# A layer norm moved into the next layer's software pipeline, two chunks ahead, with a reordered expert routing

## The chip, the cores and the metric

One Trainium2 chip; the program runs on 1 of its cores. The metric is device time in microseconds (us) of one execution, median of the runs. The engines are named PE (TensorE), DVE (VectorE), ACT (ScalarE), POOL (GpSimd) and SP (SyncE, which issues most DMAs).

## The reference, cut to what matters

A network of four blocks on 32 images of 16x16 tokens with 64 channels. The change sits behind and before the third block's experts, which choose two experts for each image from the mean of its tokens:

```
t = t + L2_attn(ln(t))
u = ln(t)                                   # "a3", kept in A
logits = mean over tokens of u @ Wr + br    # one row per image
rw = softmax(softmax(logits) * scale); top_w, top_i = top_k(rw, 2); top_w = softmax(top_w)
out = sum over the 2 experts of top_w * (gelu(u @ W1 + b1) @ W2 + b2)
t = t + ln(out + u) * gamma + beta          # "l3" is this norm, its result is x4
h = ln(t) + linear_attention(rmsnorm(ln(t), n1)); t = t + h + rmsnorm(h, n2)
t = t + token_experts(ln(t))                # 2 of 8 experts for each token
```

A norm over the 64 channels is computed with matmuls: one with the matrix "centre" subtracts the mean, ACT squares, one with the matrix "mean" gives the variance, ACT takes Ln and then Exp with scale -0.5, and DVE multiplies the centred values by the result.

## The kernel before

Activations lie as 128 partitions (two halves of the images, 64 channels each) by 4096 columns, cut into NCH = 8 chunks of 512 columns. PSUM is eight banks of 128x512 fp32, used whole. Every engine runs its own instruction list in order; the lists are written out by hand, and semaphores tie them (`when(step, n)`: the n-th time of a step; `chunk(op, c)`: the same for the last pipeline).

The order of the work around the change:

- Norm "a3" of all chunks (`ln_tensor`, `ln_scalar`, `ln_vector`, lines 308 to 338), then eight reductions for the image means (L989), then the routing: small softmaxes and a top-2 on 16 partitions. PE meanwhile runs 16 selections (L1910) that gather each half of the images, paced by ACT's copies (L1508). Then PE spreads the chosen experts over the partitions (L1915, L1916, step "r3_chosen"), and DVE copies them out (L1067, L1068), selects the bias `b1sel` (L1070, L1071) and turns the choice into digits of an integer (L1072 to L1081), `expert2` (L1082), which PE loads into registers to address the expert weights.
- The middle experts, an image at a time: PE (L1956), ACT's gelu (L1529), DVE's fp16 cast (L1118), POOL's remainder (L674), PE (L1933), DVE's mix (L1103, L1107), whose last step is `y3_kept`.
- Norm "l3" of all eight chunks by the same helpers, on banks 0 to 6; DVE scales it (L1126), adds it to X with gamma (L1128) and adds beta (L1131), which gives `x4_ready`. Then DVE sets up constants (L1132 to L1139).
- The last attention layer is a software pipeline over chunks: `for k in range(NCH + 3)` in every engine's list. Step k works on four chunks at once: "a4" and "n4" of chunk k (norms; PE L1982 and L1975, DVE L1143 and L1147), keys, values and queries of chunk k-1, the attention and "m4" of chunk k-2, and "a5", the token routing and the slot indices of chunk k-3 (PE L2048, DVE L1204 to L1266). Bank 0 holds a4's centred values, bank 1 its variances and n4's mean squares, banks 2 and 3 keys, values and queries, 4 and 5 the attention, 6 and 7 chunk k-3. The second slot index of a chunk (L1254, step `index5_1`) is what POOL waits for: it then sends the chunk's rows to DRAM by 16 indirect DMAs (L692), in four groups of four.
- When all 128 of these have landed, the experts of the last layer run, a tile of 512 slots at a time.

Of the kernel before, what the change touches and what calls it, by code (L numbers as in the profile page):

```python
# [7 lines left out]
ALU = mybir.AluOpType  # L8
# [57 lines left out]
    "ln_centred": [("a2_cen", 8), ("a3_cen", 8), ("l3_cen", 8)],  # L66
    "ln_variance": [("a2_var", 8), ("a3_var", 8), ("l3_var", 8)],
    "act_first": [("bias_relu", 1), ("q_sq", 8), ("k_sq", 8), ("r_ready", 8), ("xi_kept", 8), ("a2_sq", 8),
                  ("k2_sq", 8), ("k2_fourth", 8), ("k2_ln", 1), ("k2_rs", 1), ("q2_sq", 8), ("t2_kept", 8),
                  ("a3_sq", 8), ("l3_sq", 8)],  # L70
    "act_second": [("bias_exp", 1), ("qscale", 1), ("g0_sd", 1), ("q_len", 8), ("k_len", 8), ("g1_sd", 1),
                   ("bn_sd", 1), ("a2_ln", 8), ("q2_ln", 8), ("a3_ln", 8), ("sm1_exp", 1), ("sm2_exp", 1),
                   ("sm3_exp", 1), ("l3_ln", 8)],
    "act_rstd": [("a2_rstd", 8), ("q2_rs", 8), ("a3_rstd", 8), ("l3_rstd", 8)],
# [10 lines left out]
}  # L85
PLACE = {}
for _group, _steps in STEPS.items():
# [9 lines left out]
CHUNKS = {  # L97
    "pe_normed": ["a4_cen", "a4_var", "n4_ms"],
# [15 lines left out]
def network(nc, xw_d, xi_d, mats_d, vecs_d, feats_d, cw1_d, wmask_d, taps_d, wexp_d,  # L114
            w1l2_d, w2l2_d, w1l3_d, w3l3_d, w2l3_d, out_d, slots_d, results_d):
    with ExitStack() as ctx:
# [218 lines left out]
        def ln_vector(dve, t, dst):  # L335
            for c in range(NCH):
                dve.wait_ge(*when(t + "_rstd", c + 1))
                nc.vector.tensor_tensor(ch(dst, c), bank[c % 4][:, :], ch(T2, c), ALU.mult).then_inc(S(t), 1)

# [144 lines left out]
        CAPACITY = float(-(-B * N * 5 // 4 // E))  # L484

# [269 lines left out]
        def _(dve):  # L755
# [326 lines left out]
            nc.vector.tensor_copy(expert2[:, :], number).then_inc(S("expert2"), 1)  # L1082

# [40 lines left out]
            for c in range(NCH):  # L1124
                dve.wait_ge(*when("l3_rstd", c + 1))
                nc.vector.tensor_tensor(ch(T3, c), bank[c % 4][:, :], ch(T2, c), ALU.mult).then_inc(S("l3"), 1)  # L1126
                dve.wait_ge(*when("l3", c + 1))
                nc.vector.scalar_tensor_tensor(ch(X, c), ch(T3, c), vec("ga3"), ch(X, c), ALU.mult, ALU.add) \  # L1128
                    .then_inc(S("x4_part"), 1)
                dve.wait_ge(*when("x4_part", c + 1))  # L1130
                nc.vector.tensor_scalar(ch(X, c), ch(X, c), vec("be3"), None, ALU.add).then_inc(S("x4_ready"), 1)  # L1131
# [138 lines left out]

            for k in range(NCH + 3):
# [30 lines left out]
                if within(k):  # L1302
                    n4_vector(k)

# [74 lines left out]
        def _(act):  # L1379
# [206 lines left out]

            act.preload_act_table_set("natural_log_exp_and_others")
            for k in range(NCH + 3):
# [766 lines left out]
```

## Time and profile before

| | us |
|---|---|
| median of 3 runs | 1174.51 (1173.66 to 1178.11) |
| the profiled execution's own time | 1172.98 |
| its span, first to last instruction | 1171.2 |
| PE busy | 941.2 (80%) |
| DVE busy | 812.3 (69%) |
| POOL busy | 689.6 (59%) |
| ACT busy | 679.4 (58%) |

The busy shares are means over stages with different limits; none of them says what a stage waits for. The granted clock of PE was 0.907 of full speed over the whole span. In the rows further on a time is the start in us from the span's start, followed by the length, and the bracket at a row's end is the idle time of that engine before the row and what ended it.

### The profile page before, as it was taken

How to read it: one execution, taken by the hardware profiler on the slowest of the kernel's cores; microseconds unless marked ns; L12 is line 12 of the kernel's file. 1: busy time of each engine (PE TensorE's matmuls, PEld its weight loads, DVE VectorE, ACT ScalarE, POOL GpSimd, SP SyncE). 2: the span in 40 equal slices, each digit the busy share in tenths (PEclk: the TensorE clock that was granted, in tenths of full speed). 3: DMA queues.
4: the chain of work that ended last, by engine and by line, in shares of the span. 5: the costliest groups of instructions: out<-in, count | busy, mean ns of one | idle time of the engine just before them, and what ended most of it. 6: DMA issues, size and time to landing. Idle time of an engine off the chain costs nothing.

```text
span 1171.2 us, 21579 instructions
## 1 busy us (share of the span) xinstructions
PE 941.2 (80%) x6752; PEld 569.3 (49%) x6752; DVE 812.3 (69%) x1680; ACT 679.4 (58%) x1223; POOL 689.6 (59%) x787
## 2 busy tenths in 40 slices
PE   5949999969997879578788876106999999999950
PEld 3435555533446726144355543104676767676730
DVE  7985766668866623677848888404888888888848
ACT  1815555545454185745766564005888888888850
POOL 2925555533777500367604777772777777777766
PEclk9969999989999699689899998557999999999985
DMA  5000000010004200000200000100111111111105
GB/s 211 1 1 1 2 2 1 1 69 0 1 15 119 60 1 0 1 1 2 76 4 15 27 25 27 63 25 26 30 36 31 36 31 36 31 36 32 36 27 206
DMA packets 24322, 39.38 MB, mean 34 GB/s; under 512 B 6212, under 2 KB 14168, under 8 KB 23960
## 3 DMA queue, kind: packets, MB, share of 16 engines
q1 hardware_dynamic: 15128, 28.62, 7.5%
q0 software_dynamic: 9088, 9.39, 2.6%
q8 instruction: 61, 1.00, 0.4%
q14 instruction: 45, 0.37, 0.1%
HBM read 24.52 MB, written 13.47 MB: 32 GB/s over the span
## 4 chain that ended last, share of the span: by engine, by line
PE 33%; POOL 32%; issue 15%; DVE 13%; ACT 5%; DMA 1%; POOLq 0%; SPq 0%; DVEq 0%; ACTq 0%
POOL results L715 11%; POOL slots L692 11%; POOL stage L727 7%; PE bank L1725 6%; PE bank L1736 2%; POOL stage L674 2%; PE bank L1727 2%; PE bank L1801 2%; PE bank L1750 2%; PE bank L1814 1%; DVE T L813 1%; PE bank L1849 1%; PE bank L1753 1%; DVE big L824 1%; ACT T L326 1%
## 5 line engine op out<-in xcount | busy, mean ns | idle before, releaser
L2168 PE MATMUL bank<-stage,big 128*114 128x512 f16 x936 | 243.7, 383 | 1.2 <-ACT stage L1625 1.0
L1343 DVE TENSOR_TENSOR T<-bank,T 114x512 f32<-114x512 f32 x234 | 161.6, 691 | 113.1 <-ACT T L1648 112.3
L715 POOL DMA_INDIRECT results<-stage,small x156 | 153.1, 982 | 37.6 <-issue 35.9
L692 POOL DMA_INDIRECT slots<-T,index x128 | 124.5, 973 | 79.7 <-DVE index L1254 41.4
L1648 ACT ACTIVATE T<-bank 114x512 f32<-114x512 f32 x234 | 139.7, 597 | 40.8 <-PE bank L2168 40.6
L2148 PEld LDWEIGHTS bank<-l2w,stage 114*128 114x128 f16 x1872 | 120.8, 97 | 56.0 <-issue 17.4
L1631 ACT ACTIVATE stage<-T 114x512 f16<-114x512 f32 x234 | 145.5, 622 | 0.2 <-DVE T L1343 0.2
L2148 PE MATMUL bank<-l2w,stage 114*128 x1872 | 143.5, 219 | 2.2 <-POOL stage L727 1.2
L2168 PEld LDWEIGHTS bank<-stage,big 128*114 x936 | 108.3, 131 | 46.7 <-issue 9.4
L727 POOL TENSOR_TENSOR stage<-T,stage 114x512 f16<-114x512 f32 x78 | 90.1, 1155 | 50.3 <-ACT stage L1631 50.2
L1353 DVE TENSOR_TENSOR stage<-T,stage 114x512 f16<-114x512 f32 x156 | 106.6, 683 | 0.0
L1408 ACT ACTIVATE stage<-stage 128x512 f32<-128x512 f32 x64 | 40.3, 630 | 95.5 <-DVE stage L842 95.5
L838 DVE TENSOR_REDUCE small<-bank 128x8 f32<-128x512 f32 x64 | 44.3, 692 | 56.1 <-PE bank L1727 56.1
L611 POOL TENSOR_TENSOR stage<-T,vecs 128x128 f32<-128x128 f32 x64 | 26.5, 413 | 93.9 <-PE bank L1727 93.9
L1725 PE MATMUL bank<-stage 128*128 128x512 f32 x128 | 73.6, 657 | 0.0
L615 POOL TENSOR_TENSOR stage<-T,small 128x512 f32<-128x512 f32 x64 | 67.6, 1056 | 0.0
L633 POOL TENSOR_TENSOR stage<-stage 128x512 f16<-128x512 f32 x40 | 46.1, 1159 | 35.6 <-ACT stage L1460 34.6
L674 POOL TENSOR_TENSOR stage<-stage 128x256 f16<-128x256 f32 x64 | 43.9, 701 | 30.3 <-DVE stage L1118 30.3
L2137 PE MATMUL bank<-ident,stage 128*128 128x128 f16 x156 | 15.4, 221 | 56.9 <-DMA stage<-slots 56.9
L1625 ACT ACTIVATE stage<-bank 128x512 f16<-128x512 f32 x39 | 23.0, 589 | 58.8 <-PE bank L2137 58.8
L667 POOL TENSOR_TENSOR T<-A,T 128x512 f16<-128x512 f32 x8 | 8.9, 1151 | 79.9 <-ACT T L1504 79.9
L909 DVE TENSOR_TENSOR stage<-bank,big 128x512 f32<-128x512 f32 x72 | 46.9, 688 | 8.8 <-PE bank L1814 6.5
(385 smaller groups left out, 2031.1 us busy)
## 6 DMA issues: line engine op xcount, KB each, us to landing
stage<-slots SPq DMA_DIRECT2D x39, 130.0 KB, 2.1
stage<-in_w1l SPq DMA_DIRECT2D x8, 342.0 KB
stage<-in_w3l SPq DMA_DIRECT2D x8, 342.0 KB
results<-stage,small POOLq DMA_INDIRECT x156, 2.2
T<-in_xw SPq DMA_DIRECT2D x4, 512.0 KB, 5.9
X<-in_xi SPq DMA_DIRECT2D x1, 2048.0 KB, 13.9
slots<-T,index POOLq DMA_INDIRECT x128, 2.2
A<-results SPq DMA_DIRECT2D x4, 512.0 KB, 6.8
```

The lines of the kernel that those rows point to most:

```text
L615: nc.gpsimd.tensor_tensor(KX[s].rearrange("p (h k) -> p h k", h=HEADS), T2[:, bass.ds(n * WT, WT)].unsqueeze(1).broadcast_to([P, HEADS, WT ...
L674: nc.gpsimd.tensor_tensor(HID_LO[n % 4], HID[n % 4], HID_HI[n % 4], ALU.subtract).then_inc(S("low3"), 1)
L692: pool.indirect_dma_start(slots_d, bass.IndirectOffsetOnAxis(ap=index[:, k, n:n + 1], axis=0), rows5[:, n * RW:(n + 1) * RW], None).then_i ...
L715: pool.indirect_dma_start(results_d, bass.IndirectOffsetOnAxis(ap=IDS[t % 4][:, i:i + 1], axis=0), Y5[t % 2][:, i, :], None).then_inc(S(f" ...
L727: nc.gpsimd.tensor_tensor(LO5[k % 3], H5[k % 3], HI5[k % 3], ALU.subtract).then_inc(S("low5_pool"), 1)
L1343: nc.vector.tensor_tensor(H5[q], bank[3 + q][0:HB, :], S5[q], ALU.mult).then_inc(S("hid5"), 1)
L1353: nc.vector.tensor_tensor(LO5[q], H5[q], HI5[q], ALU.subtract).then_inc(S("low5"), 1)
L1631: nc.scalar.activation(HI5[q], H5[q], ACT.Copy).then_inc(S("high5"), 1)
L1648: nc.scalar.activation(S5[q], bank[q][0:HB, :], ACT.Silu).then_inc(S("silu5"), 1)
L1725: nc.tensor.matmul(bank[s][:, :], QB[s], KX[s], start=True, stop=False)
L2148: mm = nc.tensor.matmul(bank[6 + s][:, i * 128:(i + 1) * 128], H[:, i * 128:(i + 1) * 128], downs[:, bass.ds(w, 2 * C)], start=(k == 0 and ...
L2168: mm = nc.tensor.matmul(bank[q + 3 * (v // 2)][0:HB, :], big16[:, bass.ds(e * (4 * HID3) + (v * HID3 + k * HB), HB)], XT[s], start=(v % 2 ...
```

## The change

Four edits, in every engine's list that they touch:

1. The image mean of chunk c-1 is reduced right behind the norm a3 of chunk c, not behind all eight.
2. The digits of the experts are computed first, straight from PSUM; `b1sel` and the gates follow behind `expert2`. ACT's first gelu now waits for `b1sel`, and PE's first writes to banks 2 and 3 wait for the reads of them. The copy of the choice to SBUF (L1068) is dropped.
3. PE spreads the chosen experts behind the 12th of the 16 selections, not behind the last.
4. The norm l3 leaves its loop over all chunks. Chunks 0 and 1 are normed before the last pipeline; step k then norms chunk k+2. In the pipeline it uses banks 0 and 1, the same as a4, n4 and their variances, so a4's centring of chunk k+1 waits until DVE has read chunk k+2's l3 from bank 0. DVE's constants now stand ahead of l3.

```diff
-            ln_vector(dve, "a3", A)
-            for c in range(NCH):
+            def image_means(c):
                 dve.wait_ge(*when("a3", c + 1))
                 nc.vector.tensor_reduce(xmean[:, 2 * c:2 * c + 2], ch(A, c).rearrange("p (b n) -> p b n", n=N),
                                         AX, ALU.add).then_inc(S("r3_mean"), 1)
+            ln_vector(dve, "a3", A, image_means)
...
             dve.wait_ge(*when("r3_chosen", 2))
-            g2 = bank[2][:, 256:320].rearrange("p (b h k) -> p b h k", h=2, k=2)
-            for h in range(2):
...
-            link(nc.vector.tensor_copy(hot2, bank[3][:, :]))
-            link(nc.vector.tensor_tensor(hotx3, hot3, vec("b1_0", E).unsqueeze(1).broadcast_to([P, 64, E]), ALU.mult))
-            link(nc.vector.tensor_reduce(b1sel, hotx3, AX, ALU.add))
+            link(nc.vector.tensor_tensor(hotx3[0:1], chosen3[0:1],
...
             nc.vector.tensor_copy(expert2[:, :], number).then_inc(S("expert2"), 1)
+            dve.wait_ge(*when("expert2", 1))
+            link(nc.vector.tensor_tensor(hotx3, chosen3, vec("b1_0", E).unsqueeze(1).broadcast_to([P, 64, E]), ALU.mult))
+            nc.vector.tensor_reduce(b1sel, hotx3, AX, ALU.add).then_inc(S("b1sel"), 1)
+            g2 = bank[2][:, 256:320].rearrange("p (b h k) -> p b h k", h=2, k=2)
+            for h in range(2):
+                q = slice(64 * h, 64 * h + 64)
+                gate = nc.vector.tensor_copy(gate2[q].rearrange("p (b k) -> p b k", k=2), g2[q, :, h, :])
+            gate.then_inc(S("gates_kept"), 1)
...
+            def l3_vector(c):
+                dve.wait_ge(*chunk("l3_rstd", c))
+                nc.vector.tensor_tensor(ch(T3, c), bank[l3_bank(c)][:, :], T2P[c], ALU.mult).then_inc(S4("l3"), 1)
...
+            l3_vector(0)
+            l3_vector(1)
             for k in range(NCH + 3):
...
                 if within(k):
                     n4_vector(k)
+                if within(k + 2):
+                    l3_vector(k + 2)
...
-            act.wait_ge(*when("expert2", 1))
+            act.wait_ge(*when("b1sel", 1))
             steps2(act, image_scalar, 0)
-            ln_scalar(act, "l3", "eps5")
...
+                if within(k + 2):
+                    squared("l3_sq", "l3_cen", k + 2, bank[0][:, :])
                 if within(k):
                     logged("n4_ln", "n4_ms", k, bank[1][:, :], "eps6")
                     rooted("n4_rstd", "n4_ln", k)
                 if within(k - 1):
                     q4_exp(k - 1)
+                if within(k + 2):
+                    l3_logged(k + 2)
...
+                if n == 11:
+                    pe.wait_ge(*when("r3_hot", 6))
...
-            ln_tensor(pe, "l3", T1, "y3_kept", lambda c: 2 * (c + 1), left=HALF)
+            def l3_centre(c):
+                pe.wait_ge(*when("y3_kept", 2 * (c + 1)))
+                if c >= 2:
+                    pe.wait_ge(*chunk("a4", c - 2))
...
+            def l3_variance(c):
+                if c >= 2:
+                    pe.wait_ge(*chunk("n4_ln", c - 2))
...
             def a4_centre(c):
-                pe.wait_ge(*when("x4_ready", c + 1))
-                pe.wait_ge(*when("l3", min(NCH, c + 5)))
+                pe.wait_ge(*chunk("x4_ready", c))
                 if c:
                     pe.wait_ge(*chunk("a4", c - 1))
+                    pe.wait_ge(*chunk("l3", min(c + 1, NCH - 1)))
...
                 if within(k - 1):
                     q4_projected(k - 1)
+                if within(k + 2):
+                    l3_centre(k + 2)
                 if within(k):
                     mean4("n4_ms", "n4_sq", k, bank[1][:, :])
                 if within(k - 1):
                     kv4_summed(k - 1)
+                if within(k + 2):
+                    l3_variance(k + 2)
                 if within(k - 3):
                     counted5(k - 3)
```

with

```python
def l3_bank(c):
    return 2 if c == 1 else 0
```

The order of instructions at three places. First PE at the turn from step 3 to step 4 of the last pipeline, from the query projection of step 3 on. Before (L2012 is that projection, L1975 a variance or mean square, L2018 the key-value sums, L2081 and L2083 the count of chunk 0, L1982 the centring of a4 for chunk 4, L2048 that of a5 for chunk 1):

```order
L2012 MATMUL bank<-T,mats 128x512
L1975 MATMUL bank<-T,mats 128x512
L2018 MATMUL bank<-KSS,T 128x129 x4
L2081 MATMUL bank<-small,rows 128x64
L2083 MATMUL bank<-small,rows 128x64
L2083 MATMUL bank<-small,rows 128x56
```

and now (L2052 the projection, L2010 the centring of l3 for chunk 5, L2004 a mean square or variance):

```order
L2052 MATMUL bank<-T,mats 128x512
L2010 MATMUL bank<-T,mats 128x512
L2004 MATMUL bank<-T,mats 128x512
L2058 MATMUL bank<-KSS,T 128x129 x4
L2004 MATMUL bank<-T,mats 128x512
L2123 MATMUL bank<-small,rows 128x64
L2125 MATMUL bank<-small,rows 128x64
```

Two matmuls have come in: the centring of l3 ahead of n4's mean square, and its variance ahead of the count. Behind the count stand L1982 and L2048 before, and L2023 and L2090 now, in the same order.

Second, DVE at the same turn. Before (L1147 is n4 of chunk 3, the last row of step 3; L1204 is a5 of chunk 1):

```order
L1165 SCALAR_TENSOR_TENSOR T<-bank,T 128x512
L1180 TENSOR_TENSOR KVS<-bank,mats 128x256
L1147 SCALAR_TENSOR_TENSOR T<-T,vecs,A 128x512
L1204 TENSOR_TENSOR A<-bank,T 128x512
L1187 TENSOR_TENSOR T<-bank,T 128x512
```

and now (L1162 is n4, L1140 the reading of l3 of chunk 5 from bank 0, L1142 and L1145 its two additions, L1219 a5):

```order
L1180 SCALAR_TENSOR_TENSOR T<-bank,T 128x512
L1195 TENSOR_TENSOR KVS<-bank,mats 128x256
L1162 SCALAR_TENSOR_TENSOR T<-T,vecs,A 128x512
L1140 TENSOR_TENSOR T<-bank,T 128x512
L1142 SCALAR_TENSOR_TENSOR X<-T,vecs,X 128x512
L1145 TENSOR_SCALAR X<-X,vecs 128x512
L1219 TENSOR_TENSOR A<-bank,T 128x512
```

The three instructions of l3 are the last of the step, behind n4.

Third, DVE between the choice of the experts and the first cast, before (L1067 copies the gates, L1068 the choice, L1070 and L1071 make the bias, L1072 is the first of the digits):

```order
L1067 COPY small<-bank 64x32 x2
L1068 COPY T<-bank 128x512
L1070 TENSOR_TENSOR T<-T,vecs 128x512
L1071 TENSOR_REDUCE small<-T 128x64
L1072 TENSOR_TENSOR T<-T,vecs 1x512
L1074 TENSOR_REDUCE small<-T 1x64
```

and now (L1077 is the first of the digits, L1087 the integer, L1089 and L1090 the bias, L1094 the gates):

```order
L1077 TENSOR_TENSOR T<-bank,vecs 1x512
L1079 TENSOR_REDUCE small<-T 1x64
L1080 TENSOR_SCALAR small<-small 1x64
L1084 COPY T<-small 1x8
L1086 SCALAR_TENSOR_TENSOR T<-T,small 1x8 x7
L1087 CAST expert<-T 1x8
L1089 TENSOR_TENSOR T<-bank,vecs 128x512
L1090 TENSOR_REDUCE small<-T 128x64
L1094 COPY small<-bank 64x32 x2
L1098 COPY small<-bank 128x256
```

The digits come first, and the bias and the gates stand behind the integer.

## Rows read from the trace of the kernel before

**Rows 1.** Page, part 4: shares of the chain by line.
```profile
POOL results L715 11%; POOL slots L692 11%; POOL stage L727 7%; PE bank L1725 6%; PE bank L1736 2%; POOL stage L674 2%; PE bank L1727 2%; PE bank L1801 2%; PE bank L1750 2%; PE bank L1814 1%; DVE T L813 1%; PE bank L1849 1%; PE bank L1753 1%; DVE big L824 1%; ACT T L326 1%
```

**Rows 2.** Timeline of POOL, 627 to 794 us; start, length, engine, line, idle before.
```profile
627.49 1.16 POOL L692 DMA_INDIRECT slots<-T,index  x1 [41.41 <-DVE index L1254]
...
648.62 0.96 POOL L692 DMA_INDIRECT slots<-T,index  x1 [0.30 <-issue]
...
793.23 0.95 POOL L692 DMA_INDIRECT slots<-T,index  x1 [0.30 <-issue]
```

**Rows 3.** Timeline of DVE: second slot index of chunks 0, 1 and 2.
```profile
626.35 0.17 DVE L1254 CAST index<-small 128x8 uint32<-128x8 f32 x1
...
643.74 0.17 DVE L1254 CAST index<-small 128x8 uint32<-128x8 f32 x1
...
662.56 0.17 DVE L1254 CAST index<-small 128x8 uint32<-128x8 f32 x1
```

**Rows 4.** Timeline of PE and DVE, steps 2 and 3 of the last pipeline.
```profile
596.09 1.02 PE L1982 MATMUL bank<-X,mats 128*128 128x512 f32 x2
...
608.23 1.02 PE L1982 MATMUL bank<-X,mats 128*128 128x512 f32 x2
...
613.62 0.69 DVE L1204 TENSOR_TENSOR A<-bank,T 128x512 f32<-128x512 f32 x1 [2.49 <-ACT T L1546]
```

**Rows 5.** Timeline of PE and DVE across the turn from step 3 to 4.
```profile
623.26 1.10 PE L1982 MATMUL bank<-X,mats 128*128 128x512 f32 x2
...
629.35 0.74 DVE L1147 SCALAR_TENSOR_TENSOR T<-T,vecs,A 128x512 f32<-128x512 f32 x1
...
630.01 0.68 DVE L1204 TENSOR_TENSOR A<-bank,T 128x512 f32<-128x512 f32 x1
```

**Rows 6.** Timeline of PE in a late step, at the low clock.
```profile
728.40 2.08 PE L2048 MATMUL bank<-X,mats 128*128 128x512 f32 x2 [3.37 <-DVE X L1200]
```

**Rows 7.** Windows; PE busy, PEld, DVE, ACT, POOL, PEclk, DMA share, GB/s.
```profile
576.00:579.00 3.00, 0.51 (x2) 0.30 (x2) 2.89 (x5) 2.31 (x3) 2.02 (x3) 1.00 0.17 57
579.00:589.00 10.00, 4.80 (x6) 1.18 (x4) 5.62 (x15) 3.54 (x6) 4.29 (x6) 0.50 0.40 128
590.00:602.00 12.00, 9.79 (x50) 6.74 (x48) 5.50 (x10) 7.31 (x13) 0.00 (x0) 1.00 0.00 1
```

**Rows 8.** Timeline of the norm behind the middle experts, chunk 0, and after.
```profile
560.45 1.88 PE L308 MATMUL bank<-T,mats 128*128 128x512 f32 x4
...
562.28 1.10 PE L301 MATMUL bank<-T,mats 128*128 128x512 f32 x2
...
563.42 0.69 ACT L324 ACTIVATE T<-bank,vecs 128x512 f32<-128x512 f32 x1 [0.45 <-PE bank L301]
...
564.79 0.69 DVE L1126 TENSOR_TENSOR T<-bank,T 128x512 f32<-128x512 f32 x1 [2.66 <-ACT T L326]
...
566.31 0.61 DVE L1131 TENSOR_SCALAR X<-X,vecs 128x512 f32<-128x512 f32 x1
...
583.50 0.68 DVE L1143 TENSOR_TENSOR A<-bank,T 128x512 f32<-128x512 f32 x1
```

**Rows 9.** Timeline of the routing between attention and middle experts.
```profile
476.40 4.83 DVE L989 TENSOR_REDUCE small<-A 128x2 f32<-128x512 f32 x8
476.52 4.26 ACT L1504 ACTIVATE T<-A 128x512 f16<-128x512 f32 x8 [0.76 <-DVE A L338]
...
482.89 0.21 ACT L1512 ACTIVATE route<-route 16x16 f32<-16x16 f32 x1 [2.11 <-DVE route L1016]
...
495.18 0.41 DVE L1067 COPY small<-bank 64x32 f32<-64x32 f32 x2 [1.12 <-PE bank L1916]
...
497.80 0.68 DVE L1072 TENSOR_TENSOR T<-T,vecs 1x512 f32<-1x512 f32 x1
...
500.99 0.16 DVE L1082 CAST expert<-T 1x8 int32<-1x8 f32 x1
...
503.63 0.61 DVE L1118 CAST stage<-stage 128x256 f16<-128x256 f32 x2 [1.20 <-ACT stage L1529]
```

More of the change, by code:

```diff
@@ L1123, in _ @@
             steps2(dve, image_vector, 1)
[L1124 to L1127, printed above, removed]
+            def l3_vector(c):
+                dve.wait_ge(*chunk("l3_rstd", c))
+                nc.vector.tensor_tensor(ch(T3, c), bank[l3_bank(c)][:, :], T2P[c], ALU.mult).then_inc(S4("l3"), 1)
+                dve.wait_ge(*chunk("l3", c))
                 nc.vector.scalar_tensor_tensor(ch(X, c), ch(T3, c), vec("ga3"), ch(X, c), ALU.mult, ALU.add) \
-                    .then_inc(S("x4_part"), 1)
-                dve.wait_ge(*when("x4_part", c + 1))
-                nc.vector.tensor_scalar(ch(X, c), ch(X, c), vec("be3"), None, ALU.add).then_inc(S("x4_ready"), 1)
+                    .then_inc(S4("x4_part"), 1)
+                dve.wait_ge(*chunk("x4_part", c))
+                nc.vector.tensor_scalar(ch(X, c), ch(X, c), vec("be3"), None, ALU.add).then_inc(S4("x4_ready"), 1)
             nc.vector.tensor_copy(before16, mat("before")).then_inc(S("counting"), 1)
@@ L1585, in within, with l3_logged @@
                 return 0 <= c < NCH
+            def l3_logged(c):
+                logged("l3_ln", "l3_var", c, bank[l3_bank(c) + 1][:, :], "eps5")
+                rooted("l3_rstd", "l3_ln", c)
             act.preload_act_table_set("natural_log_exp_and_others")
+            for c in range(2):
+                squared("l3_sq", "l3_cen", c, bank[l3_bank(c)][:, :])
+                l3_logged(c)
             for k in range(NCH + 3):
@@ L1912, in _ @@
                 mm.then_inc(S("xs2_sel"), 1)
-            pe.wait_ge(*when("r3_hot", 6))
-            ones = vec("one")[0:HALF, :].broadcast_to([HALF, 128])
-            nc.tensor.matmul(bank[3][:, :], ones, odiag, start=True, stop=True).then_inc(S("r3_chosen"), 1)
-            nc.tensor.matmul(bank[2][:, 256:320], ones, kdiag, start=True, stop=True).then_inc(S("r3_chosen"), 1)
+                if n == 11:
+                    pe.wait_ge(*when("r3_hot", 6))
+                    ones = vec("one")[0:HALF, :].broadcast_to([HALF, 128])
+                    nc.tensor.matmul(bank[3][:, :], ones, odiag, start=True, stop=True).then_inc(S("r3_chosen"), 1)
+                    nc.tensor.matmul(bank[2][:, 256:320], ones, kdiag, start=True, stop=True).then_inc(S("r3_chosen"), 1)
             pe.wait_ge(*when("r3_diag", 1))
@@ L1986, in a4_variance @@
                     pe.wait_ge(*chunk("n4_ln", c - 1))
-                else:
-                    pe.wait_ge(*when("l3", 6))
+                    pe.wait_ge(*chunk("l3_ln", min(c + 1, NCH - 1)))
                 mean4("a4_var", "a4_sq", c, bank[1][:, :])
@@ L2001, in k4_projected @@
                 else:
-                    pe.wait_ge(*when("l3", NCH))
+                    pe.wait_ge(*chunk("l3", 1))
                 projected4("k4_proj", bank[2], c, "wk4")
@@ L2032, in den4_summed @@
                     pe.wait_ge(*chunk("h4", c - 1))
+                else:
+                    pe.wait_ge(*when("y3_kept", HALF))
                 attended4("den4", KSR, bank[4], c)
@@ L2089, in within @@
                 return 0 <= c < NCH
+            for c in range(2):
+                l3_centre(c)
+                l3_variance(c)
             for k in range(NCH + 3):
```

30 lines of the change are left out of this document (20 added, 10 removed), and 4 rows, old and new, of the table STEPS.

## The prediction

> **What bounds the kernel now.** I read the page's chain of waits first, then the timeline of POOL, and from there back to what lets POOL start. The chain gives POOL's row sends (L692) 11% of the span [rows 1]. In the timeline they stand without a pause: the first starts at 627.49, the 128th at 793.23 [rows 2]. That is 165.7 us for 127 steps, 1.305 us a send, 20.9 us for a chunk of 16; the first chunk took 21.1. Before the first send POOL had been idle for 41 us, for one DVE instruction: the slot index of chunk 0. So two things set the end of this stage: **when index 0 is made** (626.35) and **whether each later index is there** when POOL gets to it. Index 1 came 17.4 us after index 0 and index 2 another 18.8 us later [rows 3]. POOL was the bound, with 3.5 us to spare for index 1. Everything behind the sends follows them unchanged, so a microsecond at the first send, or in a pause between sends, is a microsecond at the end.
>
> **The routing (edits 1 to 3).** The eight mean reductions take 4.83 us behind the last norm; with six of them in DVE's gaps two are left, 3.6 us less [rows 9]. Not all of that counts: the first softmax's Exp on ACT ran at 482.89, but ACT first makes eight fp16 copies behind the norm, 4.26 us from 476.52 on, so it moves by about 2.0 us, and ACT's casts hold the third softmax in the same way: 1.7 us. Moving r3_chosen ahead of four selections only keeps PE from being the next to hold it; I cost it at nothing. The digits started at 497.80 behind a wait that ended at 495.18; the copies and bias steps between them, 2.6 us, go behind the integer [rows 9]. The integer comes 4.3 us earlier, at 496.7 for 500.99. But bias, gates, gates2 and the two b2 steps, some 3.3 us, now stand between it and DVE's first cast, which comes at about 500.2 where it was 503.63: 3.4 us earlier. I take **-3.8 us**, between the two, with -2 to -5 as ends. POOL's weight splitting and SP's loads for it start with the last y3_kept and shift with it; they ended 40 us before the sends.
>
> **The norm, up to index 0.** Before, a pass over one chunk from its centring to DVE's scaling took 4.34 us: centring at 560.45, variance 562.28, Ln 563.42, DVE 564.79 [rows 8]. x4 of chunk 0 was complete at 566.9, but a4 of chunk 0 was scaled only at 583.50, behind l3 of all chunks and DVE's constants. Now a4's centring starts at 567.0, its scaling at 571.3: 12.2 us gained, with the constants run while DVE waits for l3. This is given back, because l3 of chunk k+2 lies in bank 0: a4's centring of chunk k+1 cannot start before DVE's read of l3, and that read is the last but two of DVE's step, behind n4. By hops from rows 8 (1.14 from variance to Ln, 1.37 from Ln to DVE, some 0.7 for any instruction and its signal to the next engine) step 0 is: scaled 571.3, l3's centring 572.0, n4's mean square 0.86 later, its Ln at 574.0, l3's variance at 574.7, DVE's l3 at 577.3, next centring 578.0. Step 1, with its three projections behind each other on PE, comes to about 13 us: centring of chunk 2 at 591, 5.1 us ahead of 596.09 [rows 4]. At the next turn I have a row for the loss: a centring at 608.23 led to a5 at 613.62, 5.39 us, when nothing covered it [rows 4]. The centring moves from 608.23 to behind n4 and l3, about 612.7 by the old clock of that step: 4.4 us lost. Step 3 loses 0.7 at the count, which stands behind l3's variance. Sum: -5.1 + 4.4 + 0.7, **0 us**. All that is with PE at 2.4 GHz.
>
> It won't hold all the time. After the last busy stretch PE had a pause, did 0.51 us of work between 576 and 579, and the granted clock fell to 0.50 for 579 to 589; back at steady work (9.8 of 12 us busy) it was 1.00 [rows 7]. Step 0 now has some 4.3 us of PE work in 11 us, and before each centring of steps 1 to 3 PE waits 2.4 to 2.7 us. At 1.2 GHz an fp32 matmul of 512 columns (two passes, x2 in the row) took 2.08 us [rows 6], at 2.4 GHz 1.02 [rows 4]: 1.06 us more for each one on the path. Steps 0 to 3 have some fourteen of them on their path; nine at the low clock, +9, is the upper end, and none, 0, the lower. I take **+5**: the row nearest is that of 579 to 589, the same place in the program, with a like mix of pauses.
>
> The Trainium skill, TensorE: Matmul & The Clock Gate, under Loop structure matters more than you think, says that a DVE copy out of PSUM between groups of matmuls does not break the engine's warmth; by it this term would be 0. Rows 7 show the clock falling at such a place, and the row decides.
>
> **The norm, index to index.** This is the term that decides. Before, PE issued a4's centring for chunk 4 at 623.26, six microseconds before DVE ended step 3 with n4 at 629.35, so that a5 of chunk 1 followed at once, at 630.01 [rows 5]. DVE did not wait there. Now PE can't start that centring, and a5's behind it in its queue, before DVE's l3: n4 0.66, l3 0.7, then 5.39 from centring to a5: 6.8 where it was 0.66. **Each step from 4 to 6 grows by 6.1 us**, to 23.5 us, more than POOL's 20.9. DVE's two additions (1.4 us) hide in its new wait. On top of that PE has been idle for six microseconds before each such centring, so that two or three matmuls run at the low clock (1.06 us each [rows 4, 6]): +2.4. That makes 25.9. POOL, which needed index 1 21.1 us after index 0, waits 4.8 us for it, and 5.0 for index 2 and index 3. Step 7 has no l3, and a4's centring waits for nothing new. Sum **+14.8 us**; without any loss of clock 2.4 + 2.6 + 2.6 = 7.6; with the low clock for the whole path of the step (2.1 us more on each) 21.
>
> Total: -3.8 + 0 + 5 + 14.8 = **+16 us** on the profiled execution's 1172.98, 1189. The median of the runs stood 1.5 us above that execution, so I forecast **1190.5** for the median.
>
> The Trainium skill, Perfetto Trace Analysis, under Matmuls, says that independent groups of matmuls should rotate through different PSUM banks so that the evacuation of one overlaps the next. l3 of chunk k+2 and a4 of chunk k+1 are independent and share bank 0; the trace agrees so far as the old order, with separate banks, had that overlap [rows 5].
>
> **The rivals.** (a) *The clock stays up.* PE's pauses are short of those at 576 to 584, and steps of attention keep it busy. Then -3.8 + 0 + 7.6 = +4, 1178: no change that can be measured. For it: the row of 590 to 602; against: the pause before the centring grows to six microseconds. Chance 0.2. (b) *The early start wins.* The one mechanism: a4 of chunk 0 starts 12.2 us earlier, and the turn between steps costs less than POOL's spare time of 3.5 us for a chunk, since instructions off the path take up the rest. The point is an index-to-index time of 20.9 us. Then POOL never waits, the end moves by -3.8 - 12.2 = -16 us at most, 1158, less what steps 1 to 3 lose. For it: index followed index by 17.4 us, 3.5 less than a chunk's sends [rows 2, 3]. Against: DVE stands idle for PE and PE for DVE at this turn, one behind the other. Chance 0.12. (c) *Low clock throughout* the pipeline: -3.8 + 9 + 21 = +26, 1200. For it: the row of 579 to 589. Chance 0.12. (d) That edits 1 to 3 don't move the experts at all, since the first image runs at the low clock anyway, is worth 3.8 us and lies within the range.
>
> **How the numbers follow.** My own case has 0.56. 0.5% of 1174.5, 5.9 us, is about what a measurement of this kernel can tell from no change. Faster than 1168.6 is case (b) alone: 0.12. Between 1168.6 and 1180.4 lie (a) and a little of the rest: 0.22. Slower: 0.66. The range goes from 1172, somewhat under (a), to 1201, the end of (c).
>
> **What would show it.** In the changed kernel's profile: the integer for the experts about 4 us earlier; a4's first scaling about 12 + 4 us earlier, but the first send within a few us of 627.5 on either side; pauses of some 5 us in POOL's sends ahead of chunks 1, 2 and 3, each ended by DVE's index, and none later; PE idle for DVE's l3 (L1140) ahead of a4's centring (L2023), DVE idle for a5; indices 0 to 3 some 26 us apart, later ones 17 to 19. The forecast is wrong if POOL's sends stand without a pause, or if indices come closer than 21 us in steps 4 to 6.

## The result, and the profile after

| | us |
|---|---|
| before, median of 8 runs | 1174.93 (1173.66 to 1178.11) |
| after, median of 7 runs | 1188.55 (1185.87 to 1192.08) |
| after / before | 1.0117, 95% interval 1.0099 to 1.0135 |
| the profiled execution after, its span | 1189.97, 1186.8 |

The changed kernel is 1.2% **slower**, 13.6 us in the medians. In the two profiled executions its span is 15.6 us longer than before's, and the last row send comes 15.6 us later (808.82 against 793.23 [rows 2]): all of the loss is made by then. From that send to the end it is 378.0 us in both. The page's chain still ends in POOL's work, but the sends (now L702) hold 3% of it where they held 11% [rows 1], and a matmul of the norms (L2004) has come in with 3%. That is what a chain looks like when an engine that ran without a pause now waits for others:

```profile
POOL results L725 11%; POOL stage L737 7%; PE bank L1753 6%; POOL slots L702 3%; PE bank L2004 3%; PE bank L1764 2%; PE bank L1755 2%; PE bank L1829 2%; PE bank L1778 2%; PE bank L1962 1%; DVE T L823 1%; PE bank L1842 1%; PE bank L1987 1%; PE bank L1877 1%; PE bank L1781 1%
```

The timeline of POOL after: the first send, the three that had to wait, and the last (start, length, engine, line, and the idle time before, with what ended it).

```profile
631.91 1.16 POOL L702 DMA_INDIRECT slots<-T,index  x1 [50.99 <-DVE index L1269]
...
656.28 0.96 POOL L702 DMA_INDIRECT slots<-T,index  x1 [3.79 <-DVE index L1269]
...
682.12 0.95 POOL L702 DMA_INDIRECT slots<-T,index  x1 [5.22 <-DVE index L1269]
...
706.39 0.96 POOL L702 DMA_INDIRECT slots<-T,index  x1 [3.71 <-DVE index L1269]
```
```profile
808.82 0.96 POOL L702 DMA_INDIRECT slots<-T,index  x1 [0.30 <-issue]
```

Between sends 0.3 us is usual. Before, every send of [rows 2] had it; now the sends of chunks 1, 2 and 3 wait 3.79, 5.22 and 3.71 us for DVE's index, 11.8 us over the usual, and none waits later. The first send is 4.4 us later than 627.49. The sends ran 0.6 us closer elsewhere, and 4.4 + 11.8 - 0.6 is the 15.6.

The timeline of DVE after: the second slot index of chunks 0 and 1 (L1269 now).

```profile
630.77 0.17 DVE L1269 CAST index<-small 128x8 uint32<-128x8 f32 x1
...
655.33 0.17 DVE L1269 CAST index<-small 128x8 uint32<-128x8 f32 x1
```

The interval is 24.56 us; the next are 25.84, 24.27 and 17.22; before they were 17.39 and 18.82 [rows 3], then 17.44. A chunk's sends take 20.9. Three intervals have grown past that, by 7.2, 7.0 and 6.8 us.

The turn from step 3 to step 4 after, PE and DVE (L1162 is n4, L1140 the reading of l3 of chunk 5 from bank 0, L2023 the centring of a4 of chunk 4, L1219 a5 of chunk 1):

```profile
633.78 0.74 DVE L1162 SCALAR_TENSOR_TENSOR T<-T,vecs,A 128x512 f32<-128x512 f32 x1
634.44 0.69 DVE L1140 TENSOR_TENSOR T<-bank,T 128x512 f32<-128x512 f32 x1
...
635.27 2.05 PE L2023 MATMUL bank<-X,mats 128*128 128x512 f32 x2 [6.22 <-DVE T L1140]
...
641.96 0.69 DVE L1219 TENSOR_TENSOR A<-bank,T 128x512 f32<-128x512 f32 x1 [5.53 <-ACT T L1563]
```

Read it by the brackets. DVE ends n4, reads l3, and only then PE, idle for 6.22 us, starts the centring. At the low clock that takes 2.05 us for 1.10 [rows 5]. DVE in turn is idle for 5.53 us until a5. Before, a5 started 0.66 us after n4 [rows 5]; now 8.18.

The granted clock after, by windows (columns as in [rows 7]):

```profile
563.00:577.00 14.00, 8.40 (x10) 1.98 (x9) 4.65 (x6) 6.33 (x10) 7.95 (x12) 0.63 0.24 70
577.00:593.00 16.00, 11.35 (x37) 6.30 (x37) 7.50 (x13) 7.30 (x12) 2.32 (x3) 0.79 0.19 62
593.00:612.00 19.00, 15.14 (x49) 9.02 (x49) 9.73 (x17) 10.45 (x17) 0.00 (x0) 0.82 0.00 1
```
```profile
629.00:635.00 6.00, 0.05 (x3) 0.00 (x0) 5.40 (x20) 1.19 (x2) 2.47 (x3) 0.70 0.03 9
635.00:639.00 4.00, 3.73 (x6) 1.60 (x6) 1.36 (x3) 0.89 (x2) 3.09 (x4) 0.60 0.09 28
```

Before, the same three windows had 1.00, 0.68 and 1.00, and the next, to 630, is at 1.00 in both. The first two before:

```profile
563.00:577.00 14.00, 12.66 (x29) 5.05 (x27) 11.81 (x17) 13.31 (x23) 8.92 (x11) 1.00 0.23 67
577.00:593.00 16.00, 8.19 (x24) 3.71 (x24) 9.10 (x21) 7.29 (x12) 5.78 (x8) 0.68 0.27 88
```

With 0.50 as the low level (1.2 GHz) and 1.00 as the high one, 0.63 in 14 us is 10.4 us at the low clock; the three windows together have 24 us of it, and before 10. The low clock came back in the pause of each turn.

Step 0 after: l3 of chunk 0, the centring of a4 (L2023), its variance, a4 scaled (L1158), l3 of chunk 2 read.

```profile
560.54 0.69 DVE L1140 TENSOR_TENSOR T<-bank,T 128x512 f32<-128x512 f32 x1
...
562.72 1.74 PE L2023 MATMUL bank<-X,mats 128*128 128x512 f32 x2 [0.55 <-DVE X L1145]
...
565.14 2.07 PE L2004 MATMUL bank<-T,mats 128*128 128x512 f32 x2 [0.69 <-ACT T L1555]
...
568.63 0.69 DVE L1158 TENSOR_TENSOR A<-bank,T 128x512 f32<-128x512 f32 x1 [2.69 <-ACT T L1563]
...
576.54 0.69 DVE L1140 TENSOR_TENSOR T<-bank,T 128x512 f32<-128x512 f32 x1 [0.69 <-ACT T L1563]
```

a4 of chunk 0 is scaled 14.9 us earlier than in [rows 8]. Yet index 0 comes 4.4 us later. The variance has 2.07 us where it had 1.10 [rows 8].

The routing, rows of both kernels. Before: the last scaling of the norm a3, and the last y3_kept.

```profile
475.80 0.69 DVE L338 TENSOR_TENSOR A<-bank,T 128x512 f32<-128x512 f32 x1 [0.63 <-ACT T L326]
```
```profile
561.78 0.35 DVE L1107 TENSOR_SCALAR T<-stage,small 128x256 f32<-128x256 f32 x1
```

After: the same scaling, the integer (L1087), the first casts (L1131), the last y3_kept (L1120).

```profile
476.55 0.69 DVE L341 TENSOR_TENSOR A<-bank,T 128x512 f32<-128x512 f32 x1
```
```profile
497.74 0.16 DVE L1087 CAST expert<-T 1x8 int32<-1x8 f32 x1
...
501.09 1.19 DVE L1131 CAST stage<-stage 128x256 f16<-128x256 f32 x3
```
```profile
557.52 0.35 DVE L1120 TENSOR_SCALAR T<-stage,small 128x256 f32<-128x256 f32 x1
```

The execution after happened to be 0.75 us later already at that scaling, ahead of all edits but the first. So I count from it: the integer stands 21.2 us behind the scaling where it stood 25.2, the first cast 24.5 where it stood 27.8, and the end of the last y3_kept 81.3 where it stood 86.3: **5.0 us gained** in these two executions, 3.3 of them at the first cast. The other 1.7 lie within the experts, whose length differs from execution to execution: from the first cast to the last y3_kept it is 55.2 to 58.5 us (mean 57.0) in the nine kernels of this document that have edits 2 and 3, and 58.5 and 58.9 us in the two that don't. From the last y3_kept to index 0 it is 72.9 us (557.87 to 630.77) where it was 64.2 (562.13 to 626.35): **8.7 us lost**.

### The profile page after: what moved, and what is told of

Its sections match the earlier page's. It is cut to its first block, busy times and chain, and to the rows that moved or that the text cites. A ratio compares the mean times of both kernels' runs of the same rounds, so it can differ in the third digit from the quotient of the medians.

```text
span 1186.8 us, 21576 instructions
## 1 busy us (share of the span) xinstructions
PE 956.5 (81%) x6752; PEld 580.0 (49%) x6752; DVE 815.5 (69%) x1679; ACT 678.7 (57%) x1222; POOL 687.2 (58%) x787
## 3 DMA queue, kind: packets, MB, share of 16 engines
q0 software_dynamic: 9088, 9.39, 2.6%
## 4 chain that ended last, share of the span: by engine, by line
PE 39%; POOL 22%; DVE 18%; issue 12%; ACT 8%; DMA 1%; SPq 0%; POOLq 0%; DVEq 0%
POOL results L725 11%; POOL stage L737 7%; PE bank L1753 6%; POOL slots L702 3%; PE bank L2004 3%; PE bank L1764 2%; PE bank L1755 2%; PE bank L1829 2%; PE bank L1778 2%; PE bank L1962 1%; DVE T L823 1%; PE bank L1842 1%; PE bank L1987 1%; PE bank L1877 1%; PE bank L1781 1%
## 5 line engine op out<-in xcount | busy, mean ns | idle before, releaser
L702 POOL DMA_INDIRECT slots<-T,index x128 | 124.5, 973 | 101.1 <-DVE index L1269 63.7
L2004 PE MATMUL bank<-T,mats 128*128 128x512 f32 x80 | 49.0, 706 | 13.8 <-ACT T L1555 13.0
```

The lines of the kernel that those rows point to most:

```text
L702: pool.indirect_dma_start(slots_d, bass.IndirectOffsetOnAxis(ap=index[:, k, n:n + 1], axis=0), rows5[:, n * RW:(n + 1) * RW], None).then_i ...
L2004: nc.tensor.matmul(out, mat("mean"), T2P[c], start=True, stop=True).then_inc(S4(op), 1)
```

## The experiments

All are variants of the kernel after or before. "y3 to index" is the time from the end of the last y3_kept to index 0 in the profiled execution; "intervals" are those between indices 0, 1, 2 and 3; "pauses" those of POOL ahead of chunks 1, 2 and 3. They come from one execution of each kernel. The ratio compares a kernel with executions of before taken along with it, whose median moved between 1174.9 and 1175.8 us. So a difference between two medians of this table carries about 1 us beside its own scatter.

| kernel | median | ratio to before, 95% | y3 to index | intervals | pauses |
|---|---|---|---|---|---|
| before | 1174.9 | | 64.2 | 17.4 18.8 17.4 | none |
| after | 1188.6 | 1.0117 (1.0099 to 1.0135) | 72.9 | 24.6 25.8 24.3 | 3.8 5.2 3.7 |
| e1_routing | 1171.4 | 0.9965 (0.9952 to 0.9977) | 67.2 | 17.5 17.2 17.4 | none |
| e2_norm | 1194.1 | 1.0156 (1.0124 to 1.0187) | 71.8 | 24.7 25.8 24.3 | 3.8 5.2 3.7 |
| e3_read_early | 1177.7 | 1.0021 (1.0004 to 1.0037) | 71.3 | 21.2 19.7 20.8 | none |
| e4_fillers | 1184.1 | 1.0072 (1.0051 to 1.0094) | 72.5 | 23.2 23.1 22.5 | 2.2 2.3 1.7 |
| e5_fill_early | 1181.9 | 1.0051 (1.0032 to 1.0071) | 64.7 | 25.8 24.9 25.3 | 5.0 4.4 4.8 |
| e6_free_banks | 1166.8 | 0.9930 (0.9907 to 0.9953) | 60.8 | 17.4 17.2 17.4 | none |
| e7_means_last | 1173.3 | 0.9984 (0.9965 to 1.0003) | 67.0 | 17.3 17.7 17.4 | none |
| e8_pool_later | 1174.0 | 0.9998 (0.9980 to 1.0015) | 65.1 | 17.6 17.5 17.4 | none |
| e9_both | 1171.3 | 0.9969 (0.9957 to 0.9981) | 64.3 | 21.2 21.2 19.3 | none |

### Which part loses: e1_routing and e2_norm

Edits 1 to 3 alone, and edit 4 alone. The first takes the norm l3 back into one loop, in all three lists (from the kernel after; DVE's shown), the second takes the routing back:

```diff
-            l3_vector(0)
-            l3_vector(1)
...
+            for c in range(NCH):
+                dve.wait_ge(*when("l3_rstd", c + 1))
+                nc.vector.tensor_tensor(ch(T3, c), bank[c % 4][:, :], ch(T2, c), ALU.mult).then_inc(S("l3"), 1)
```

```diff
-            ln_vector(dve, "a3", A, image_means)
+            ln_vector(dve, "a3", A)
...
-            act.wait_ge(*when("b1sel", 1))
+            act.wait_ge(*when("expert2", 1))
```

> The routing edits alone (1 to 3), the norm behind the middle experts left as before. My theory (the loss is all in edit 4): the last y3_kept comes 4 to 5 us earlier and so does POOL's first send, the sends stand without a pause, 1170 us, ratio to before 0.995 to 0.997. Rival (the reordered routing costs in the experts' stage or later, so that it shares in the loss): 1175 or more.

> Edit 4 alone, the routing as before. My theory: the changed kernel plus what the routing gave, 1192 to 1194 us, POOL's pauses ahead of chunks 1 to 3 as in the changed kernel (3.5 to 5 us each). Rival (routing shares in the loss): 1188 or less.

By the ratios the routing alone is 0.35% faster, 4.1 us, and the norm alone 1.56% slower, 18.3 us, with the same three pauses as after to 0.03 us. The product of the two ratios is 1.0120, and the whole change has 1.0117. So the two parts are nearly independent, and the loss is edit 4's.

### The turn: e3_read_early

DVE reads l3 out of bank 0 ahead of the gates of the token routing instead of behind n4. The two additions stay where they were.

```diff
                 if within(k - 3):
                     index5(k - 3)
+                if within(k + 2):
+                    l3_read(k + 2)
+                if within(k - 3):
                     gates_of(k - 3)
...
                 if within(k + 2):
-                    l3_vector(k + 2)
+                    l3_added(k + 2)
```

> The changed kernel with one DVE instruction of l3 (the read of bank 0) moved ahead of the gates, the same work on every engine. Theory A (the turn is a chain: DVE's read of bank 0 holds PE's next centring): from step 3 on the read comes 3 to 3.5 us earlier, PE's pause falls from 6.2 to about 3 us, index follows index by 21 to 22 us, POOL's three pauses shrink to under 1.5 us each, 1177 to 1180 us. Rival W (steps are longer because each has 2 us of DVE work and 1.7 us of ACT and PE work more, whatever the order): time within 2 us of the changed kernel, 1187 to 1190, intervals of 24 to 26 us as before.

1177.7, and the pauses are gone altogether; the intervals of 19.7 to 21.2 us are about what the sends of a chunk take. The read now stands 0.2 us behind the index and not 3.7 (627.26 and 630.77 are the two indices). The timeline of PE and DVE at the turn from step 3 to 4 (L2032 is the centring of a4 here, L1168 n4, L1225 a5):

```profile
627.47 0.69 DVE L1140 TENSOR_TENSOR T<-bank,T 128x512 f32<-128x512 f32 x1
...
628.30 2.04 PE L2032 MATMUL bank<-X,mats 128*128 128x512 f32 x2 [2.77 <-DVE T L1140]
...
630.87 0.74 DVE L1168 SCALAR_TENSOR_TENSOR T<-T,vecs,A 128x512 f32<-128x512 f32 x1
...
635.08 0.69 DVE L1225 TENSOR_TENSOR A<-bank,T 128x512 f32<-128x512 f32 x1 [2.29 <-ACT T L1572]
```

PE waits 2.77 us in the place where it waited 6.22, n4 lies inside the new wait, and a5 follows n4 by 4.2 us instead of 8.2. Nothing else of the order was touched, so the position of that one read in DVE's list is the cause of the pauses. It is worth 10.8 of the 13.6 us. The steps are still longer than before's: from n4 to a5 it is 4.2, 2.7 and 4.2 us at the three turns where it was 0.66. That hardly costs anything, as the intervals stay at POOL's 20.9 or close to it.

### The clock in the turn, and ahead of it: e4_fillers and e5_fill_early

Both put matmuls of constants into PE's pauses; nobody reads their results, and they add work to the kernel after. e4 has six in each of the turns behind steps 3, 4 and 5:

```diff
                     counted5(k - 3)
+                if k in (3, 4, 5):
+                    pe.wait_ge(*chunk("l3_ln", k + 2))
+                    for _ in range(6):
+                        nc.tensor.matmul(bank[1][:, :], mat("mean"), ...)
```

> The changed kernel with six filler matmuls (fp32, 512 columns, on constants, into bank 1, whose result nobody reads) on PE behind the count of steps 3, 4 and 5, in the pause ahead of the next centring. Theory A (chain at the turn, the low clock is an addition to it): the clock stays at 2.4 GHz in the turns, each interval of indices falls by 2 to 3 us to 22.5 to 23.5, pauses of POOL 1.5 to 2.5 us, 1180 to 1183 us. Rival C (the low clock is most of the loss): intervals of 21 us or less, no pauses, 1177 or less. Rival W: no change.

e5 has one or two of them at three places of steps 0 to 2, on bank 6:

```diff
+            pe.wait_ge(*when("y3_kept", HALF))
             for k in range(NCH + 3):
                 if within(k):
                     a4_centre(k)
+                if k < 2:
+                    filler(1)
...
                     a4_variance(k)
+                if k < 1:
+                    filler(2)
...
                     l3_variance(k + 2)
+                if k < 3:
+                    filler(2)
```

> The changed kernel with filler matmuls (fp32, 512 columns, on constants, into bank 6, read by nobody) in PE's pauses of steps 0, 1 and 2 only. Asked is why index 0 comes 72.9 us after the last y3_kept in the changed kernel, where it took 64.2 before and I had worked out 64 at the full clock. Theory clock: steps 0 to 2 ran partly at 1.2 GHz; with fillers they stay at 2.4 GHz and index 0 comes 66 to 68 us after the last y3_kept, the pauses of POOL stay, 1183 to 1185 us. Theory order (my hand count left hops out): 71 us or more, 1187 to 1190 us.

The timeline of PE in e4 at the turn, and its windows:

```profile
630.30 5.42 PE L2177 MATMUL bank<-mats 128*128 128x512 f32 x12 [0.56 <-ACT T L1559]
...
635.96 1.10 PE L2023 MATMUL bank<-X,mats 128*128 128x512 f32 x2 [0.24 <-DVE T L1140]
```
```profile
629.00:635.00 6.00, 5.44 (x22) 2.51 (x21) 4.93 (x20) 1.84 (x4) 2.09 (x2) 1.00 0.02 6
635.00:639.00 4.00, 3.76 (x9) 1.27 (x8) 2.05 (x4) 1.20 (x2) 2.95 (x4) 1.00 0.08 25
```

1184.1, 4.4 us under the kernel after and 1 us above the time expected, with pauses of 1.7 to 2.3: the clock has a share of the pauses, and most of them is left when it is taken away. The centring takes 1.10 us for 2.05, and the clock stays at 1.00 where it had 0.70 and 0.60. From the start of n4 to that of a5 it is now 6.73, 6.74 and 6.75 us at the three turns; in the kernel after it is 8.18, 9.39 and 8.54, and before it was 0.66. So in a step **6.1 us are the turn itself and 2.0 the low clock** (1.4 to 2.7 at the three). That makes 8.1, while the intervals between indices grew by 7.0 on average. The rest is the stretch from a5 to the index: 13.4, 13.4 and 12.7 us after, 13.7, 15.2 and 13.8 before. The 15.2 is a loss of clock in that one execution of before (0.55 from 647 to 650 us, where e1, with the same code, has 13.6 us); against e1's 13.8, 13.6 and 13.7 the work behind the turn has become 0.5 us shorter on average.

The windows of e5:

```profile
563.00:577.00 14.00, 12.14 (x31) 4.75 (x30) 6.49 (x8) 6.83 (x12) 8.54 (x13) 1.00 0.25 70
577.00:593.00 16.00, 13.02 (x54) 7.86 (x54) 7.69 (x13) 9.37 (x16) 2.18 (x3) 1.00 0.19 64
593.00:612.00 19.00, 17.64 (x70) 10.26 (x69) 11.30 (x22) 13.19 (x23) 0.00 (x0) 1.00 0.00 0
```

With the clock at 1.00 all the way, y3 to index is 64.7 us, within 0.5 of before's 64.2 and 1.3 us under the 66 to 68 expected, and the kernel is 6.7 us faster than after although it does more. So the 8.2 us between 72.9 and 64.7 are the low clock's. The turns of steps 4 to 6, which e5 leaves alone, keep their pauses, 1.4 us longer in sum than after's; so the gain is 6.7 and not 8.

### Both remedies: e9_both

The edits of e3 and e5 together.

> The changed kernel with both remedies that leave the shared bank as it is: DVE's early read of l3 and the fillers in steps 0 to 2. If the loss has two parts that add (the turns from step 3 on, the low clock before index 0), index 0 comes 63 to 66 us after the last y3_kept, the sends have no pause, 1169 to 1172 us, level with the routing alone. If the parts overlap: 1174 or more.

e3 gained 10.8 us on after and e5 6.7; the sum would be 1171.1, and e9 has 1171.3. Its profiled execution, at 1178.5, is the slowest of its eight; it stood 5.8 us later than after's already at the last scaling of a3, ahead of both edits, and the table's columns for it count from behind that. Two causes that add up, in two places, account for the loss: with both taken away the changed kernel stands where the routing alone stands.

### The norm without a shared bank: e6_free_banks

In steps 0 and 1 banks 4 to 7 are idle, since the attention of the pipeline first comes in step 2 and chunk k-3 in step 3. This kernel norms l3 of chunks 2 to 4 in step 0 and of 5 to 7 in step 1, on those banks, so that a4's centring no longer waits for any l3.

```diff
         def l3_bank(c):
-            return 2 if c == 1 else 0
+            return 2 * c if c < 2 else 4 + 2 * (c % 2)
+
+        def joined(k, i):
+            c = 2 + 3 * k + i
+            return c if 0 <= k < 2 else None
...
                 if c:
                     pe.wait_ge(*chunk("a4", c - 1))
-                    pe.wait_ge(*chunk("l3", min(c + 1, NCH - 1)))
...
+                if joined(k, 1):
+                    l3_vector(joined(k, 1))
                 if within(k):
                     n4_vector(k)
-                if within(k + 2):
-                    l3_vector(k + 2)
+                if joined(k, 2):
+                    l3_vector(joined(k, 2))
```

> The changed kernel with the norm of chunks 2 to 7 in steps 0 and 1, three chunks a step, on banks 4 to 7, which the pipeline doesn't use before step 2; no bank is shared with a4 and no new wait stands at a turn. Theory A (the shared bank makes the loss, the early start of a4 is a gain by itself): POOL's sends without a pause, index 0 some 59 to 62 us after the last y3_kept, 1165 to 1169 us, under the routing alone. Rival W (a norm spread over the steps costs its work wherever it stands): index 0 at 66 us or more behind it, 1172 or more.

The windows of e6, and its first and last send:

```profile
563.00:577.00 14.00, 12.05 (x27) 4.53 (x26) 11.06 (x14) 11.38 (x21) 8.59 (x11) 1.00 0.23 69
577.00:593.00 16.00, 11.90 (x53) 7.35 (x52) 10.19 (x17) 9.75 (x17) 2.33 (x3) 1.00 0.20 65
593.00:612.00 19.00, 17.12 (x81) 10.81 (x79) 13.23 (x29) 13.91 (x26) 0.00 (x0) 1.00 0.00 0
```
```profile
619.35 1.16 POOL L706 DMA_INDIRECT slots<-T,index  x1 [38.77 <-DVE index L1273]
```
```profile
785.86 0.96 POOL L706 DMA_INDIRECT slots<-T,index  x1 [0.30 <-issue]
```

1166.8, **faster than both kernels**: 8.1 us under before, 21.7 under after, and 4.6 under e1, which it equals in the routing. The matmuls of l3 fill PE's pauses, the clock stays up without fillers, and y3 to index is 60.8. The sends stand without a pause and end 7.4 us before those of before. The early norm is thus worth some 4 us against e1 (4.1 by the ratios, whose intervals just touch, with four runs of e6), once it costs no turn. How much of that is the earlier a4 and how much the clock, which in e1 is low for 17 us ahead of index 0, e6 does not separate, nor the other banks from the other steps in which the norm stands. At the same full clock e5, with the shared bank, needs 64.7 us to index 0, and e6 3.9 less.

### The routing: e7_means_last and e8_pool_later

e7 is e1 with edit 1 undone, the means behind all of the norm again:

```diff
-            ln_vector(dve, "a3", A, image_means)
+            ln_vector(dve, "a3", A)
+            for c in range(NCH):
```

> The routing edits alone, with edit 1 undone (image means behind the whole norm again). My prediction gave edit 1 1.7 us; by that 1173 us, and the integer of the experts 1.7 us later, counted from the last scaling of a3. Theory contention (the softmax chain on DVE, moved into POOL's eight subtractions, is stretched by them and gives nearly all of it back): the integer 0.4 to 0.9 us later, time within 1 us of the routing alone.

The integer stands 21.8 us behind the last scaling, with edit 1 in place 21.2, before 25.2. Edit 1 is worth 0.6 us there, and edits 2 and 3 3.4. In the medians e7 is 1.9 us above e1, where under 1 was expected, and the two intervals overlap: in the time it is unclear. The first Exp of the softmax does come earlier with edit 1, 4.9 us behind the scaling in e1 and 7.1 in e7; at the second it is 10.8 and 11.4. For the reason see DVE's tiny instructions in the routing. In the kernel after, timeline of ACT, DVE and POOL (POOL's row is eight subtractions in one, from 477.98 on; L1531 is the Exp of the softmax):

```profile
477.98 8.93 POOL L677 TENSOR_TENSOR T<-A,T 128x512 f16<-128x512 f32 x8 [82.98 <-ACT T L1523]
...
484.97 0.86 DVE L1044 TENSOR_SCALAR route<-route 16x8 f32<-16x8 f32 x1
485.86 1.08 DVE L1045 TENSOR_TENSOR route<-route 16x16 f32<-16x16 f32 x1
...
487.17 0.16 DVE L1027 TENSOR_TENSOR route<-route 16x16 f32<-16x16 f32 x1
487.37 0.21 ACT L1531 ACTIVATE route<-route 16x16 f32<-16x16 f32 x1 [5.72 <-DVE route L1027]
```

An instruction on 16x8 or 16x16 elements takes 0.86 and 1.08 us while POOL subtracts, and 0.16 once POOL has ended at 486.91. e8 is e1 with POOL's loop held back to the input of the second softmax:

```diff
+            pool.wait_ge(*when("sm2_in", 1))
             for c in range(NCH):
```

> The routing edits alone, with POOL's eight subtractions (the fp16 remainders of the experts' inputs) held back until the second softmax's input is ready. Theory contention: the DVE instructions between the first and the second Exp that took 0.44 to 1.08 us take 0.15 to 0.2, and the second Exp comes 2.5 to 3.5 us behind the first where it took 5.9. Rival (those instructions are slow by themselves, through their shape or a wait): still 0.4 to 1.1 us. The whole time I expect within 2 us of the routing alone, since PE's selections now start later and ACT's casts hold the third softmax.

The same stretch in e8 (L1039 and L1040 are the two instructions, L1520 the Exp, L672 POOL's subtractions):

```profile
483.52 0.16 DVE L1039 TENSOR_SCALAR route<-route 16x8 f32<-16x8 f32 x1
483.71 0.16 DVE L1040 TENSOR_TENSOR route<-route 16x16 f32<-16x16 f32 x1
...
484.30 0.21 ACT L1520 ACTIVATE route<-route 16x16 f32<-16x16 f32 x1 [2.49 <-DVE route L1022]
484.34 5.60 POOL L672 TENSOR_TENSOR T<-A,T 128x512 f16<-128x512 f32 x5 [88.96 <-DVE route L1022]
...
485.55 0.16 DVE L1011 TENSOR_REDUCE route<-route 16x2 f32<-16x16 f32 x1
...
485.75 0.89 DVE L1012 TENSOR_TENSOR route<-route 16x16 f32<-16x16 f32 x1
...
486.67 1.08 DVE L1013 TENSOR_TENSOR route<-route,vecs 16x16 f32<-16x16 f32 x1
```

The same two instructions now take 0.16 each, and those behind POOL's start at 484.34 take 0.89 and 1.08. A reduction among them (485.55) keeps 0.16. First to second Exp is 2.7 us; with POOL beside it 5.9 in e1 and in after; before, where POOL ended 1 us ahead of the second Exp, 4.3. That is where edit 1's gain went: the softmax was moved under POOL's subtractions. The Trainium skill, GPSIMD Engine Reference, under Specifications, says that GpSimd's SBUF interfaces are shared with VectorE and contend where VectorE has two SBUF inputs or runs in a two-port mode. By that the rows agree for the two-input instructions and for the reduction; the TENSOR_SCALAR at 484.97 has one such input and is stretched too, and in which mode it runs no row shows. As a remedy e8 fails: 1174.0, 2.6 us above e1, where under 2 was expected. From the first Exp to the first cast of the experts it takes 22.8 us (481.61 to 504.44) where e1 takes 19.6 (479.37 to 499.00): what hangs on POOL's results now comes later than what the softmax had to wait for. In the profiled execution the stages behind won this back, 55.2 us for the experts where e1 has 57.0 and 65.1 from y3 to index for 67.2, so no trace shows where the 2.6 us of the medians lie.

## Why the prediction was right, and where its steps missed

It said 1190.5, and the median is 1188.6; the loss was to be 16 us and is 15.6 by the spans of the profiled executions, 13.6 by the medians. The mechanism is the forecast one, shown by e3: DVE's late read of the shared bank makes the pauses. That the total is so close is luck: one of its terms is 3.7 us too small and another 3.0 too large.

- **What bounds**: right. The sends follow one another as soon as they may, and each microsecond at the first or in a pause is one at the end: 4.4 + 11.8 - 0.6 against 15.6.
- **Routing**, -3.8: measured -5.0 in the traces, at the end of the range given, and -4.1 by e1's ratio. The digits first were sized well: first cast 3.3 us earlier, forecast 3.4. Of its parts, edit 1 was put at 1.7 and gave 0.6, since I costed the softmax's steps as if nothing ran beside them. Another 1.7 us came within the middle experts, whose stage took 56.8 us from the first cast where it took 58.5. As that stage takes 55.2 to 58.5 us with the new routing, one execution can't show such a gain; whether it is one, and where it is won, stays open.
- **Up to index 0**, +5 (0 to 9): measured +8.7. This is the **term that was mis-sized most**. Its first half, that the early start is given back at full clock, is right: e5 has 64.7 us against 64.2. The low clock cost 8 us and not 5. I took the middle between no matmul and nine by one window of ten microseconds [rows 7], while the low clock lay on 24 us.
- **Index to index**, +14.8 in pauses: measured 11.8. A step was to grow by 6.1 us for the turn and 2.4 for the clock. The turn is 6.1, as e4 shows at full clock. The clock is 2.0 by the difference of after and e4; over three turns that is about 1.5 of the 3.0 us missed. The other half is the stretch from a5 to the index, which the sum left at 13.7 us and which took 13.4, 13.4 and 12.7, probably because PE had more of it ready; that reason is argued from the order and no run isolates it.
- **Later steps**: no pauses, as forecast; the interval to the index of step 7, ahead of which no l3 is read, is back at 17.2 us.

The rivals. (a), the clock stays up: fell, with 0.63 to 0.82 in the windows; e5 shows its time for the first half. (b), the early start wins: fell, as an interval of 24.6 us is over 20.9. e6, with neither the shared bank nor an l3 at the turns, has a gain of the kind that (b) looked for, 3.4 us to index 0 on before and no pause; but it moves the norm to other steps too, so the bank is not tested there alone. (c), the low clock throughout: ahead of index 0 its price came true (+8.7 for +9), though the low clock lay on 24 us and not on all; behind it (c) is wrong, as only the matmuls after each pause were slow. (d), no effect of the routing: fell, as e1 is 0.9965 with its interval under 1.

On the two rules that the prediction set beside rows. The Trainium skill, TensorE: Matmul & The Clock Gate, under Loop structure matters more than you think, was taken to put the term up to index 0 at 0; the windows have the clock at 0.63 there, and the cost is 8 us. In the loop of that section the next matmuls follow immediately. In this chain each matmul waits for ACT and DVE in turn, and PE's waits between 560 and 612 us are 0.6 to 2.5 us, so the prediction carried the rule beyond its loop. The Trainium skill, Perfetto Trace Analysis, under Matmuls, says that independent groups should rotate through PSUM banks. e6 does that, and no centring of a4 waits for another chunk's l3.

## What to carry to other kernels

A PSUM bank that two stages of a software pipeline share is an order between queues: the writer waits for the read, and everything behind the read's place in the other engine's list becomes idle time of both. Put that read ahead of whatever doesn't need it, or use banks that the pipeline's first steps leave idle, which also fills TensorE's pauses there. Before moving work ahead of a bound engine, compare the time from one of its inputs to the next with its own time for one (here 17.4 and 20.9 us, 3.5 to spare): an edit that costs less than this in a step is free there, as e3 shows, and all beyond it comes out at the end, once for each step that carries it.

## What the runs showed of the hardware

- **The clock can fall at another place in the same code.** e1 has the code of before behind y3 and needs 67.2 us to index 0 instead of 64.2. Its windows:

```profile
563.00:577.00 14.00, 8.61 (x17) 2.89 (x15) 13.57 (x18) 10.37 (x17) 9.33 (x11) 0.83 0.28 86
577.00:593.00 16.00, 11.76 (x35) 7.01 (x36) 5.41 (x15) 6.29 (x10) 1.62 (x3) 0.62 0.14 49
```

  Before, the first of these was at 1.00 and the second at 0.68: 10 us at the low clock there, 17 here. This execution is 6.1 us ahead of before's at the last y3_kept (1.3 of it stands at the last scaling of a3, ahead of edits 2 and 3), and at index 0 only 3.1. e7 and e8 have the same code there and need 67.0 and 65.1 us. Why the fall comes earlier was not tried.
- **Matmuls that nobody needs can pay.** With those of e5 in it the changed kernel is 6.7 us faster than without; ahead of a chain of dependent matmuls they hold the clock at 1.00.
- **Tiny VectorE instructions are not cheap beside GpSimd**: 0.16 us grows to as much as 0.86 to 1.08 while POOL runs two-input subtractions (rows of 477.98 and 484.34), and the reduction at 485.55 keeps its 0.16.
